# Last cross attention: values products of a turn in two runs instead of four, softmax totals on the whole TensorE array from sums that GpSimd folds

**Profiler page.** How to read it: one execution, slowest core, us unless ns; L and a number is a source line. 1 busy time by engine, 2 the same in 40 slices (tenths; PEclk the granted TensorE clock), 3 DMA queues, 4 the chain that set the end, 5 groups by cost and what they waited for, 6 DMA issues and landing times. The chain is left out here.

```text
span 4903.2 us, 76709 instructions
## 1 busy us (share of the span) xinstructions
PE 4032.0 (82%) x28627; PEld 2455.7 (50%) x28631; DVE 3202.5 (65%) x5519; ACT 2379.5 (49%) x4513; POOL 1422.2 (29%) x1147
## 2 busy tenths in 40 slices
PE   3399999679279984588887799999999999999854
PEld 2133333358233332366665466666666666666532
DVE  3499999522277746533333388787878787878757
ACT  3288888424178861133332255555555555555420
POOL 0200000000300000011110066566656665666510
PEclk7599999779689985577777899999999999999977
DMA  5322221000065400000000100000000000000001
GB/s 158 66 45 52 45 50 42 1 20 19 17 97 82 67 2 13 14 0 0 0 0 8 54 1 14 1 14 14 1 14 1 14 1 14 1 1 1 1 19 35
DMA packets 119690, 122.86 MB, mean 25 GB/s; under 512 B 21264, under 2 KB 97648, under 8 KB 118992
## 3 DMA queue, kind: packets, MB, share of 16 engines
q1 hardware_dynamic: 119240, 118.20, 11.3%
q10 hardware_dynamic: 144, 0.52, 0.0%
HBM read 102.95 MB, written 15.73 MB: 24 GB/s over the span
## 5 line engine op out<-in xcount | busy, mean ns | idle before, releaser
L832 DVE TENSOR_REDUCE att_peak.1<-psS 128x1 f32<-128x512 f32 (+1 forms) x1024 | 580.7, 633 | 94.5 <-PE psS L702 94.4
L2634 POOL TENSOR_TENSOR key_sums_0.1<-key_sums_0.1,prob_0.1 128x512 f32<-128x512 f32 x256 | 402.4, 1572 | 29.0 <-POOL key_sums_0.1 L2629 0.4
L801 ACT ACTIVATE att_probT.1<-psT 128x512 f32<-128x512 f32 (+1 forms) x682 | 368.8, 568 | 74.8 <-PE psT L731 33.1
L2634 POOL TENSOR_TENSOR key_sums_1.1<-key_sums_1.1,prob_1.1 128x512 f32<-128x512 f32 x256 | 386.2, 1509 | 28.7 <-POOL key_sums_1.1 L2634 0.4
L2473 ACT COPY prob_0.1<-psS 128x1024 f32<-128x1024 f32 (+1 forms) x224 | 203.7, 954 | 323.4 <-PE psS L2372 323.3
L832 DVE TENSOR_REDUCE att_peak.2<-psS 128x1 f32<-128x512 f32 (+1 forms) x512 | 266.7, 569 | 137.6 <-PE psS L702 135.7
L702 PE MATMUL psS<-key_stack.1,query_stack.1 64*128 64x512 bf16 (+1 forms) x1024 | 272.2, 387 | 94.6 <-DMA key_stack.1<-key_parts 48.2
L2473 ACT COPY prob_1.1<-psS 128x1024 f32<-128x1024 f32 (+1 forms) x224 | 203.7, 954 | 296.3 <-PE psS L2372 296.3
L748 PE MATMUL psM<-att_probT.1,quad_values.1 128*9 128x256 f32 (+1 forms) x3840 | 306.0, 391 | 19.4 <-issue 19.4
L2543 DVE TENSOR_TENSOR att_highest.1<-att_highest.1,prob_1.1 128x1024 f32<-128x1024 f32 (+1 forms) x160 | 280.7, 1754 | 53.7 <-ACT prob_1.1 L2473 46.4
L2543 DVE TENSOR_TENSOR att_highest.1<-att_highest.1,prob_0.1 128x1024 f32<-128x1024 f32 (+1 forms) x160 | 271.1, 1695 | 56.5 <-ACT prob_0.1 L2473 49.9
(11 more groups left out here) (675 smaller groups left out, 9043.8 us busy)
## 6 DMA issues: line engine op xcount, KB each, us to landing
key_stack.1<-key_parts SPq DMA_DIRECT2D x384, 58.0 KB
key_stack.2<-key_parts SPq DMA_DIRECT2D x96, 200.1 KB
ctx_rows.1<-in_ctx_dram SPq DMA_DIRECT2D x8, 1536.0 KB
key_parts<-split_parts.1 SPq DMA_DIRECT2D x8, 1200.8 KB, 5.7
ctx_keys_0.1<-in_ctx_dram SPq DMA_DIRECT2D x4, 768.0 KB
ctx_keys_1.1<-in_ctx_dram SPq DMA_DIRECT2D x4, 768.0 KB
query_stack.1<-query_parts SPq DMA_DIRECT2D x192, 16.0 KB
ctx_values_0.1<-in_ctx_dram SPq DMA_DIRECT2D x4, 768.0 KB
```

Of the source, the lines that this page charges most:

```text
L801: last = self.k.nc.scalar.activation(probs[:, blks[0]:blks[-1] + 1, :].rearrange("p b q -> p (b q)"), bank[0:w, 0:len(blks) * S], ACT.Exp)
L832: self.k.nc.vector.tensor_reduce(self.peak[:, 2 * h + s, c:c + 1], self.score_bank[m % 3][:, 0:w], AX_X, ALU.max).then_inc(self.peak_done. ...
L2634: nc.gpsimd.tensor_tensor(acc, acc, own[:, h, c * BANK:(c + 1) * BANK], ALU.add).then_inc(self.summed.sem, 1)
```

**Starting point.**

| what | value |
|---|---|
| median of 3 runs | 4894.95 us (4885.61 to 4895.87) |
| profiled execution, its own time | 4905.05 us |
| its span in the trace | 4903.2 us |
| busy over the span: PE, PEld, DVE, ACT, POOL | 82%, 50%, 65%, 49%, 29% |
| mean granted TensorE clock | 0.882 of full |
| last cross attention, passes of the loop | about 2810 to 4645 us |

**Reference program.**

```python
x = x + _L3_xattn_ref(_layernorm(x, axis=-1), ctx_2048, L3_xattn_Wq, L3_xattn_Wkv, L3_xattn_null_kv, L3_xattn_Wout, ...)

def _L3_xattn_ref(x, context, Wq, Wkv, null_kv, Wout, ln_scale, ln_bias):
    HEADS, DH = (16, 64)
    ...
    q = _split_heads(jnp.einsum('bnd,df->bnf', x, Wq))
    kv = jnp.einsum('bmc,cf->bmf', context, Wkv)
    k, v = jnp.split(kv, 2, axis=-1)
    ...
    k = jnp.concatenate((nk, k), axis=-2)          # the null key and value ahead
    v = jnp.concatenate((nv, v), axis=-2)
    q = q * scale
    sim = jnp.einsum('bhid,bhjd->bhij', q, k)
    attn = jax.nn.softmax(sim, axis=-1)
    out = jnp.einsum('bhij,bhjd->bhid', attn, v)
    out = out.transpose(0, 2, 1, 3).reshape(b, -1, INNER)
    out = jnp.einsum('bnf,fd->bnd', out, Wout)
    ...                                            # layer norm
```

**Change tried.** The seven pairs of key blocks of a values product (s = 0 to 6) were multiplied in runs of 2, 2, 2 and 1 at the head of the groups g = 0 to 3 of a pass. Now s = 0 to 3 stand at the head of g = 0 and s = 4 to 6 at the head of g = 2. The running sums of a head had two halves of 256 columns (even and odd key blocks), which `pe_total` added up while it multiplied with ones: four products, each on half of the array's columns. Now GpSimd adds the second half to the first with one more operation for each head, and `pe_total` does two products on the whole array, whose weights are ones in the columns of their head and zeros elsewhere. Counts of semaphores follow.

```diff
--- before.py
+++ after.py
@@ -2221,6 +2221,7 @@
     CHUNKS = (KB + 1) // 2
     NULL = KTAIL + 1
     KEYS = KB * P
+    MEETS = [range(0, 4), (), range(4, 7), ()]
 
     def __init__(self, k, mem):
         self.k = k
@@ -2241,7 +2242,7 @@
         self.shift = sb("att_shift", [P, 2 * QT], ctx=mem)
         self.rtotal = sb("att_rtotal", [P, S], ctx=mem)
         self.null = sb("null_key", [P, 1], ctx=mem)
-        self.ones = sb("att_ones", [P, self.HD], ctx=mem)
+        self.ones = sb("att_ones", [P, 2, P], ctx=mem)
         self.ctx_loaded = k.flag("ctx_loaded_0")
         self.prepared = k.flag("c3_prepared", "ident_in")
         self.made = [k.flag("projection_made_0", "key_done"), k.flag("projection_made_1", "value_done")]
@@ -2292,7 +2293,7 @@
     def finish(self):
         T = self.TURNS
         self.ctx_loaded.passed(32 * B)
-        self.prepared.passed(3)
+        self.prepared.passed(5)
         for bank in range(2):
             self.made[bank].passed(self.count[bank])
             self.taken[bank].passed(self.count[bank])
@@ -2303,7 +2304,7 @@
             sig.passed(T)
         for sig in (self.lowered, self.exped):
             sig.passed(8 * T)
-        self.summed.passed(12 * T)
+        self.summed.passed(14 * T)
         for sig in (self.totalled, self.inverted, self.out_done):
             sig.passed(T)
 
@@ -2395,13 +2396,11 @@
 
     def pe_total(self, pe, i):
         nc = self.k.nc
-        pe.wait_ge(*self.summed(12 * (i + 1)))
+        pe.wait_ge(*self.summed(14 * (i + 1)))
         if i + 1 < self.TURNS:
             pe.wait_ge(*self.lowered(8 * (i + 2)))
-        for part in range(2):
-            for h in range(2):
-                last = nc.tensor.matmul(self.peaks[h * self.HD:(h + 1) * self.HD, 0:S], self.ones[:], self.acc[i % 2][:, h, part * S:(part + 1) * S],
-                                        start=(part == 0), stop=(part == 1))
+        for h in range(2):
+            last = nc.tensor.matmul(self.peaks[:, 0:S], self.ones[:, h, :], self.acc[i % 2][:, h, 0:S], start=(h == 0), stop=(h == 1))
         last.then_inc(self.totalled.sem, 1)
 
     def pe_meet(self, pe, i, s):
@@ -2421,14 +2420,14 @@
 
     def pe_run(self, pe):
         T = self.TURNS
-        pe.wait_ge(*self.prepared(3))
+        pe.wait_ge(*self.prepared(5))
         for n in range(8):
             self.pe_project(pe, ("ctx", 0, n))
         for i in range(-1, T + 3):
             scores, softmax, meets = 0 <= i < T, 0 <= i - 1 < T, 0 <= i - 2 < T
             for g in range(4):
                 if meets:
-                    for s in self.of_run(g):
+                    for s in self.MEETS[g]:
                         self.pe_meet(pe, i - 2, s)
                 if softmax and g == 0:
                     self.pe_turn_peak(pe, i - 1)
@@ -2468,7 +2467,7 @@
         act.wait_ge(*self.scored(g + 1))
         if i >= 2:
             act.wait_ge(*self.met(g - 2 * self.CHUNKS + 1))
-            act.wait_ge(*self.summed(12 * (i - 2) + 6 + max(s, 1)))
+            act.wait_ge(*self.summed(14 * (i - 2) + 7 + max(s, 1)))
         at, w = s * BANK, len(self.of_chunk(s)) * S
         nc.scalar.copy(self.prob[i % 2][:, :, at:at + w], k.psS[:, 2 * (g % 2):2 * (g % 2) + 2, 0:w]).then_inc(self.kept.sem, 1)
 
@@ -2503,7 +2502,10 @@
 
     def dve_prepare(self, dve):
         nc = self.k.nc
-        nc.vector.memset(self.ones[:], 1.0).then_inc(self.prepared.sem, 1)
+        nc.vector.memset(self.ones[:], 0.0).then_inc(self.prepared.sem, 1)
+        dve.wait_ge(*self.prepared(1))
+        for h in range(2):
+            nc.vector.memset(self.ones[:, h, h * self.HD:(h + 1) * self.HD], 1.0).then_inc(self.prepared.sem, 1)
         for i in range(2):
             nc.vector.tensor_copy(self.keyT[i][:, KC:self.KEYS], self.null[:].broadcast_to([P, self.KEYS - KC])).then_inc(self.prepared.sem, 1)
 
@@ -2622,7 +2624,7 @@
         nc = self.k.nc
         own, acc = self.prob[i % 2], self.acc[i % 2][:, h, :]
         done = 8 * i + 4 * h
-        summed = 12 * i + 6 * h
+        summed = 14 * i + 7 * h
         pool.wait_ge(*self.exped(done + 1))
         if i >= 2 and h == 0:
             pool.wait_ge(*self.totalled(i - 1))
@@ -2636,6 +2638,8 @@
         pool.wait_ge(*self.summed(summed + 5))
         tail = acc[0:self.NULL, 0:S]
         nc.gpsimd.tensor_tensor(tail, tail, own[0:self.NULL, h, 6 * BANK:6 * BANK + S], ALU.add).then_inc(self.summed.sem, 1)
+        pool.wait_ge(*self.summed(summed + 6))
+        nc.gpsimd.tensor_tensor(acc[:, 0:S], acc[:, 0:S], acc[:, S:2 * S], ALU.add).then_inc(self.summed.sem, 1)
 
     def pool_run(self, pool):
         for i in range(self.TURNS):
```

**Predicted.** The prediction took TensorE to bound the last cross attention's loop, at about 27.7 us a pass; 35 us saved less 22 given back made 13 to 15 us faster: 4880 us, range 4855 to 4912.

**Effect.** Slower: a run takes 0.73% more time than it did.

The changed kernel took 4929.22 us in the median of 4 runs (4926.31 to 4933.48), the kernel before 4895.18 us (4885.61 to 4895.87). The ratio is 1.0073 with a 95% interval of 1.006 to 1.0086: 0.7% slower, where 0.3% faster was forecast. The time lies above the range.

The account below looks back on a forecast made before the run.

Parts of the forecast that it names:

- TensorE's saving: In the last cross attention's loop, fewer half-array/whole-array changes save TensorE an estimated 0.5 to 0.6 us a pass, some 35 us.
- The stall given back: At a pass's end, TensorE, with less work behind the scores, waits for VectorE's division: about 0.35 us a pass, 22 us.
- the 0.2 of the forecast: Net gain a pass in the loop: 35 us saved less 22 given back over 62 passes, 13 to 15 us faster.
- The prediction's slower outcome: Longer first values run and GpSimd's work stretch VectorE's maxima; stall exceeds saving by 0.4 us a pass: 4920 us; slower chance 0.18.
- one pass for all: The forecast took the saving of a plain pass of the loop, 0.5 to 0.6 us, for all 62: some 35 us.
- GpSimd's fold "fits in the idle time": GpSimd's added operation, an estimated 0.7 us a head, fits in the 10.5 us that GpSimd idles a turn.

**Why the prediction was wrong.**

**The main cause.** Putting the values product into two runs took a run of 1.9 us of TensorE's work out of a stretch in which TensorE waits for VectorE anyway, and put it where no wait hides it. This happens in the three passes of a batch that also transpose the next context. There the third values projection needs a PSUM bank that VectorE's copy of a context piece frees, and VectorE comes to that copy only behind its maxima, 15.0 us after the spread of the shift in both kernels. TensorE's waits for that copy rose from 22.7 us (21 waits) to 54.5 us, those passes from 30.0, 30.0 and 29.1 us to 31.2, 33.3 and 31.1, 46.5 us in all. With four runs in those passes alone and the rest of the change kept, the kernel took 4886.5 us instead of 4929.2; with all of the change kept and VectorE's copy moved one maximum earlier, it took 4873.1, where the kernel before with the same move took 4871.3. Either one takes away the whole loss, so the loss needs both: the moved product and the late copy.

**TensorE's saving: right in kind and size.** The prediction gave 0.5 to 0.6 us a pass less work for TensorE. A plain pass shows it: the values product went from 6.16 us (1.88, 1.88, 1.87 and 0.53) to 5.92 (3.61 and 2.31), the projections in the second and fourth group, which no longer follow a values run, from 1.98 and 0.59 to 1.87 and 0.53, the totals from 0.91 to 0.86, and the runs ahead of the second projection (0.58 to 0.49) and of the totals (1.92 to 1.82) gave about 0.2 more; the sum is 0.65 us. The Trainium skill, page TensorEngine Tiling (Array Packing), section Key Properties, says that a change of tiling mode drains TensorE; by that rule a projection with fewer such changes beside it should be shorter, and the trace agrees: 1.98 us between a values run and the scores, 1.87 between whole-array work and the scores, 1.79 between whole-array work on both sides.

**The stall given back: right in kind, too large in plain passes.** It forecast 0.35 us a pass of waiting for the division. In a plain pass TensorE's last key projection went from 1.91 to 2.08 us up to the next values run, so 0.17 was given back. Net 0.48 us a pass was won, more than the 0.2 of the forecast. The prediction's slower outcome, 4920 us by a longer wait for the division in every pass, comes near the measured time by another way than the real one: TensorE's matmuls waited 14.1 us for divisions in the changed kernel, in 21 waits, and the plain pass got shorter.

**The step that failed: one pass for all.** The sum multiplied one plain pass by 62. 21 of the passes are of another kind, with a wait that plain passes haven't, and the same edit costs there 1.2, 3.3 and 2.0 us. The wait stood in the trace of the kernel before, 22.7 us in 21 times, and the prediction put it at nothing. Between the first and the last pass in the traces 42 passes won 17.0 us and 21 lost 46.5, which makes 29.5 us more where 13 to 15 less was forecast. Of the 3.3 us of the second one, 1.7 is the longer first values run of the next pass, 0.6 a wait for the division, and 1.6 that TensorE ran slower behind its 2.88 us wait, less 0.6 for the last values run, which moved from behind the wait to ahead of it, and the shorter runs beside it. The rows of the windows there in the changed kernel (window in us, length, busy PE and instructions, granted clock, DMA share, GB/s):

```profile
3157.90:3160.87 2.97, 0.09 (x2) 1.00 0.00 0
3160.87:3163.35 2.48, 2.48 (x16) 0.75 0.00 0
3163.35:3164.34 0.99, 0.99 (x5) 0.50 0.00 0
3164.34:3166.82 2.48, 2.48 (x17) 0.76 0.00 0
3166.82:3173.28 6.46, 5.84 (x23) 1.00 0.01 1
```

A granted clock of 0.50 is the lower of the two levels, 1.2 GHz of 2.4; it fell in the work behind the wait and was full again by 3166.82. The three runs in it took 2.48, 0.99 and 2.48 us where the same runs at full clock take 1.89, 0.53 and 1.93. This happened behind 8 of the 21 waits, at about 1.6 us each, some 13 of the 46.5 us (an estimate from these rows).

**GpSimd's fold "fits in the idle time": wrong as argued.** It does fit, and it still isn't free with four runs, since it moves GpSimd's additions against VectorE's maxima, and the two slow each other by where they meet. With the four runs put back and the fold kept, the pair of maxima ahead of the reciprocal took 4.38 us instead of 3.59, plain passes 28.2 us instead of 27.7, and the kernel 4921.3 us; with the whole-array totals alone and no fold (the odd key blocks' sums left out), it was 3.60 us, 27.7 us and 4901.1 us, within 0.1% of the kernel before. In the first of these the pair's first maximum started when a GpSimd addition had 1.08 us to go and took 2.17 us; in the kernel before it started with 0.29 us to go and took 1.38. The Trainium skill, page SBUF — State Buffer, section Who interferes with whom, says that a VectorE `tensor_tensor` with both inputs in SBUF contends with GpSimd's reads. The trace agrees: such a maximum of 128x1024 takes 1.22 us in the first of a pass, where it starts 0.63 us ahead of GpSimd's addition, and 2.1 to 2.2 where it starts with about 1 us of an addition to go. In the changed kernel the order is another: the first maximum of the pair starts 0.04 us ahead of an addition and takes 1.23 us, the pair 3.44, and the fold cost nothing that shows in a plain pass. The two halves of the change therefore don't add up: with the fold and the new totals in four runs 4921.3 us, with the merged runs alone 4948.5 us, with both 4929.2.

**Was there a gain beneath?** With VectorE's copy moved in both kernels, the changed one took 4873.1 us and the one before 4871.3. With the copy moved, the change moves the time by nothing that these runs can tell. Between the first and the last pass of the two traces it does win 6.5 us (1781.9 against 1788.4): the 42 passes are 18.2 us shorter and the 21 context passes 11.7 us longer, with TensorE still waiting 7.9 us for context copies and 18.3 us for divisions, where the kernel before with the moved copy has 0 and 2.8 us. But the changed one took as much longer behind that last pass (296.8 against 290.3 us). That stretch took 286 to 297 us in the eight traces, so whether the change has a gain of 6.5 us beneath that the spread hides stays open.

**What to carry to other kernels.**

Before moving work within an engine's fixed order, look at every kind of pass and not at the commonest one: work that stands ahead of a wait for a slower chain is free as far as the wait would last without it, and moved out of there it costs its full time. Check it by measuring from the last common event to the end of the wait; if that distance is the other engine's, TensorE's work inside it isn't on the path. Then it can pay more to move the step of the other engine that is waited for, which here was worth 25 us of the medians in the old order and 56 in the new.

**What the runs showed of the hardware.**

TensorE's clock fell behind waits that a summary hardly shows: the mean granted clock over 2880 to 4560 us was 0.99 in the changed kernel and 1.00 before. Each of the seven batches there has waits of 2.50, 2.88 and 2.42 us. Behind the 2.88 us one the clock fell each time, which makes the second context pass 33.3 us in every batch. Behind the 2.42 us one it stayed full, and behind the 2.50 us one it fell in the first batch alone, where the projection took 3.60 us instead of 2.05 and the pass 32.7 us instead of 31.2. With the merged runs alone the waits were as long, but there a projection behind 2.50 us of waiting took 3.42 us and one behind 2.87 us kept its 2.05: the length of the wait alone doesn't tell. In the kernels whose waits for the context copy stayed at 1.4 us or below, the mean was 1.00.
